# Moving the rounding and splitting of expert weights, and the token codes, in an eight-core kernel of two attentions and two expert layers

### What does this kernel compute?

```python
x = x + attn_a(layernorm(x))     # linear attention: (q @ k.T) @ v, 8 heads, no softmax
x = x + ffn(layernorm(x))        # 8 experts, top 2 by score
x = x + attn_b(layernorm(x))     # softmax attention, 16 heads
x = x + ffn(layernorm(x))

def ffn(x):                      # B, S, D = x.shape; E = 8 experts, hidden 352
    xt = x.reshape(B * S, D)
    scores = xt @ Wg.T
    topk_scores, topk_idx = jax.lax.top_k(scores, 2)
    gate = silu(jnp.einsum('td,ehd->teh', xt, W1))
    up = jnp.einsum('td,ehd->teh', xt, W2)
    y = jnp.einsum('teh,edh->ted', gate * up, W3)
    onehot = jax.nn.one_hot(topk_idx, E, dtype=x.dtype)
    w = jnp.einsum('tke,tk->te', onehot, topk_scores)
    return jnp.einsum('te,ted->td', w, y).reshape(B, S, D)
```

### What does the change do?

In the linear attention ScalarE copies `vk_wo` and `fold` first and rounds the weights behind them. The load of `pack_r` gets a semaphore of its own, and GpSimd writes the token codes of both expert layers in the linear attention as soon as that load is there; both layers read them from kept buffers. The eight rests are subtracted in four places: 3 experts before the top 2 as before, 1 behind the split of the token weights, 1 behind `slot_weight`, 3 behind `weight_at`.

```diff
--- before.py
+++ after.py
@@ -295,6 +295,7 @@
         next_inverted = s.sem("next_inverted")
 
         zeroed = s.sem("zeroed")
+        routing_here = s.sem("routing_here")
         w_here = [s.sem(f"w_here{n}") for n in range(W_CHUNKS)]
         w_high = s.sem("w_high")
 
@@ -314,7 +315,7 @@
             sp.dma_start(first_in.all[:], io["pack_first"]).then_inc(first_here, 16)
             sp.dma_start(c.x[:, CT:, :], io["x"][:, CT:, :]).then_inc(x_in[1], 16)
             sp.dma_start(fold_in.all[:], io["pack_fold"]).then_inc(fold_here, 16)
-            sp.dma_start(c.pack_r.all[:], io["pack_r"]).then_inc(later_in, 16)
+            sp.dma_start(c.pack_r.all[:], io["pack_r"]).then_inc(routing_here, 16)
             for n in range(W_CHUNKS):
                 sp.dma_start(c.w_in[:, w_chunk(n)], io["w_in"][:, w_chunk(n)]).then_inc(w_here[n], 16)
             for e in range(0, E, E // 2):
@@ -323,12 +324,18 @@
             sp.dma_start(c.pack_b.all[:], io["pack_b"]).then_inc(later_in, 16)
             sp.wait_ge(first_here, 16)
             sp.dma_start(c.x_rows[0:1, :], c.ident[0:1, 0:D]).then_inc(later_in, 16)
-            sp.wait_ge(later_in, 16 * 5)
+            sp.wait_ge(routing_here, 16)
+            sp.wait_ge(later_in, 16 * 4)
 
         @block.gpsimd
         def _(pool):
             nc.gpsimd.memset(c.minus_half[:], -0.5).then_inc(zeroed, 1)
             padded.zero(zeroed)
+            pool.wait_ge(routing_here, 16)
+            for tiles, codes in c.token_codes.items():
+                for t in range(tiles):
+                    nc.gpsimd.tensor_scalar(codes[:, t * P:(t + 1) * P], c.pack_r["minus_iota"], -float(tiles), float(t + 1),
+                                            ALU.mult, ALU.add).then_inc(zeroed, 1)
 
         @block.scalar
         def _(act):
@@ -340,14 +347,14 @@
             for u, (lo, hi) in enumerate(HALVES):
                 act.wait_ge(xt_ready, u + 1)
                 nc.scalar.activation(xnt[:, lo * P:hi * P], p_t[u][:], ACT.Copy).then_inc(xnt_ready, 1)
+            act.wait_ge(vkwo_ready, 1)
+            nc.scalar.activation(vk_wo[:], p_fold[:, 1], ACT.Copy).then_inc(vkwo_copied, 1)
+            act.wait_ge(fold_ready, 1)
+            nc.scalar.activation(fold[:], p_fold[:, 2], ACT.Copy).then_inc(fold_copied, 1)
             for n in range(W_CHUNKS):
                 at = w_chunk(n)
                 act.wait_ge(w_here[n], 16)
                 nc.scalar.activation(c.w_high[:, at], c.w_in[:, at], ACT.Copy).then_inc(w_high, 1)
-            act.wait_ge(vkwo_ready, 1)
-            nc.scalar.activation(vk_wo[:], p_fold[:, 1], ACT.Copy).then_inc(vkwo_copied, 1)
-            act.wait_ge(fold_ready, 1)
-            nc.scalar.activation(fold[:], p_fold[:, 2], ACT.Copy).then_inc(fold_copied, 1)
 
             next_norm.root(act, range(0, CT), 1)
             act.wait_ge(next_inverted, 1)
@@ -453,7 +460,7 @@
     WARM_RANK, WARM_TABLE, WARM_GATHER = 1, 2, 1
     PITCH = T + 2
     GROUP = 4
-    W_EARLY = 3
+    W_PARTS = (0, 3, 4, 5, E)
 
     XT_LEAD, HID_LAG, DOWN_LAG, SUM_LAG = 2, 1, 2, 3
     SUM_RING = 3
@@ -492,7 +499,7 @@
         slot_weight = s.sb("slot_weight", [P, ITEMS, 2, CODES], F32R)
         token_at = s.sb("token_at", [P, CODES])
         weight_at = s.sb("weight_at", [P, CODES])
-        token_codes = s.sb("token_codes", [P, T * P])
+        token_codes = c.token_codes[T]
         spread = [s.sb(f"spread{u}", [P, T * P], F32R) for u in range(SUM_RING)]
         x_parts = [s.sb(f"x_parts{u}", [P, 2, P], F32R) for u in range(3)]
         y_parts = [s.sb(f"y_parts{u}", [P, 2, D], F32R) for u in range(SUM_RING)]
@@ -534,7 +541,6 @@
         turn_ready = sem("turn_ready")
         turn_copied = sem("turn_copied")
         y_ready = sem("y_ready")
-        codes_ready = sem("codes_ready")
         x_high = sem("x_high")
         if first:
             pads_zeroed = sem("pads_zeroed")
@@ -587,9 +593,6 @@
                 nc.gpsimd.indirect_dma_start(x_slot[:, j, :], None, x_rows,
                                              bass.IndirectOffsetOnAxis(ap=x_index[:, j:j + 1].bitcast(U32), axis=0)).then_inc(gathered[j % len(gathered)], 16)
 
-            for t in range(T):
-                nc.gpsimd.tensor_scalar(token_codes[:, t * P:(t + 1) * P], c.pack_r["minus_iota"], -float(T), float(t + 1),
-                                        ALU.mult, ALU.add).then_inc(codes_ready, 1)
             pool.wait_ge(x_stored, 32)
             pool.wait_ge(index_ready, 1)
             for j in range(AHEAD):
@@ -649,8 +652,8 @@
             def then(ins):
                 own.wait(own.did(ins))
 
-            def split_weights(lo, hi):
-                for e in range(lo, hi):
+            def split_weights(n):
+                for e in range(*W_PARTS[n:n + 2]):
                     nc.vector.tensor_tensor(c.w_in[:, e].bitcast(F32R), c.w_in[:, e], c.w_high[:, e].bitcast(F32), ALU.subtract).then_inc(w_low, 1)
 
             own.did(nc.vector.memset(minus_round[:], -ROUND))
@@ -663,7 +666,7 @@
             for t in range(HALF, T):
                 norm.apply(c.xn[:, t, :], t).then_inc(xn_ready, 1)
             if first:
-                split_weights(0, W_EARLY)
+                split_weights(0)
             for u, (lo, hi) in enumerate(HALVES):
                 score = p_score[u][:, 0:HALF * E].rearrange("p (t e) -> p t e", t=HALF)
                 dve.wait_ge(scores_ready, u + 1)
@@ -683,6 +686,8 @@
             high, low = (weight_parts[:, n, :].rearrange("p (t k) -> p t k", k=TOP) for n in range(2))
             then(nc.vector.tensor_copy(high, weights))
             own.did(nc.vector.tensor_tensor(low, weights, high.bitcast(F32), ALU.subtract))
+            if first:
+                split_weights(1)
 
             dve.wait_ge(rank_ready, 1)
             rank = p_rank[:, 0:E * PITCH].rearrange("p (e t) -> p t e", e=E)
@@ -707,6 +712,8 @@
                 nc.vector.tensor_tensor(slot_weight[:, :, n, :], in_slot[:],
                                         weight_parts[:, n, :].bitcast(F32).unsqueeze(2).broadcast_to([P, ITEMS, CODES]),
                                         ALU.mult).then_inc(weights_ready, 1)
+            if first:
+                split_weights(2)
 
             dve.wait_ge(table_ready, 1)
             nc.vector.tensor_copy(x_index[:], p_table[:, 0:CODES]).then_inc(index_ready, 1)
@@ -715,13 +722,12 @@
             then(nc.vector.tensor_reduce(experts_over[:], ended[:], axis=AX_X, op=ALU.add))
             nc.vector.tensor_copy(expert[:], experts_over[:]).then_inc(expert_ready, 1)
             own.did(nc.vector.tensor_copy(token_at[:], p_table[:, 0:CODES]))
-            if first:
-                split_weights(W_EARLY, E)
             dve.wait_ge(weight_table_ready, 1)
             then(nc.vector.tensor_copy(weight_at[:], p_weight[:, 0:CODES]))
             nc.vector.tensor_tensor(weight_at[:], weight_at[:], p_weight[:, CODES:2 * CODES], ALU.add).then_inc(weight_at_ready, 1)
-            dve.wait_ge(codes_ready, T)
             dve.wait_ge(weight_at_ready, 1)
+            if first:
+                split_weights(3)
 
             for j in STEPS:
                 nxt = j - 1
@@ -1413,6 +1419,7 @@
         c.pack_first, c.pack_fold, c.pack_r, c.pack_b = (Pack(ctx, nc, name) for name in PACKS)
         c.ident, c.iota = c.pack_first["ident"], c.pack_r["iota"]
         c.w_in, c.w_out = c.sb("w_in", [P, E, 2, HID]), c.sb("w_out", [P, E, HID_PARTS, D])
+        c.token_codes = {tiles: c.sb(f"token_codes{tiles}", [P, tiles * P]) for tiles in (TILES, OWN_TILES)}
         c.w_high = c.sb("w_high", [P, E, 2, HID], F32R)
         c.x_rows = nc.dram_tensor("x_rows", (1 + TILES * P, D), F32, kind="Internal").ap()
         norms = [Norm(nc, c, f"n{n}", TILES) for n in range(3)] + [Norm(nc, c, "n3", OWN_TILES, by_pool=True)]
```

### What did one profiled run look like?

The page is one execution under the profiler, slowest core; times in us unless marked ns, Lnnn a source line. Parts: engine busy times, 40 slices in busy tenths (PEclk is TensorE's granted clock), DMA queues, the critical chain, the costliest instruction groups (busy, mean ns, idle before and its releaser), DMA issues. The chain is left out here.

```text
span 334.6 us, 5807 instructions; the slowest of 8 cores (330.4 to 334.6 us)
## 1 busy us (share of the span) xinstructions
PE 298.6 (89%) x1956; PEld 224.4 (67%) x1956; DVE 233.2 (70%) x603; ACT 162.8 (49%) x337; POOL 60.8 (18%) x73
## 2 busy tenths in 40 slices
PE   8769894999999996687999999999999969799994
PEld 3555481899999994343666666676666535689993
DVE  3637883787777875499888787988970364387882
ACT  2433960333333333579657767676678430234331
POOL 0002228332233100007101103000000023423200
PEclk9978555899999999699999999999999985699999
DMA  7980001211110200001100200110000000301400
GB/s 191 313 294 34 31 0 31 25 26 25 24 25 16 18 2 0 0 1 41 26 0 2 63 2 2 31 35 2 0 2 0 3 31 16 39 19 25 24 2 31
DMA packets 4125, 12.15 MB, mean 36 GB/s; under 512 B 1057, under 2 KB 1698, under 8 KB 3842
## 3 DMA queue, kind: packets, MB, share of 16 engines
q1 hardware_dynamic: 2882, 9.30, 9.6%
q0 software_dynamic: 1216, 2.49, 5.5%
HBM read 9.16 MB, written 1.05 MB: 31 GB/s over the span
## 5 line engine op out<-in xcount | busy, mean ns | idle before, releaser
L1162 DVE TENSOR_REDUCE s_row_max<-s_bank 128x1 f32<-128x512 f32 x128 | 80.6, 684 | 14.0 <-PE s_bank L1291 13.9
L1101 ACT ACTIVATE s_prob<-s_bank 128x512 f32<-128x512 f32 x128 | 68.9, 607 | 30.4 <-PE s_bank L1319 29.8
L1319 PE MATMUL s_bank<-s_q_st,k_pad 128*128 128x256 f32 x256 | 55.2, 305 | 0.8 <-ACT s_whole L1088 0.6
L1319 PEld LDWEIGHTS s_bank<-s_q_st,k_pad 128*128 128x128 f32 x256 | 42.9, 189 | 18.1 <-ACT s_prob L1101 8.5
L587 POOL DMA_INDIRECT f_x_slot<-x_rows,f_x_index x38 | 40.1, 1056 | 78.5 <-ACT f_y_parts L630 53.0
L1291 PE MATMUL s_bank<-k_pad,s_q_st 128*128 128x512 f32 x128 | 52.4, 422 | 1.9 <-DVE s_row_max L1162 1.5
L737 DVE COPY f_turned<-f_bank 128x512 f32<-128x512 f32 (+2 forms) x44 | 27.2, 619 | 31.3 <-PE f_bank L826 26.6
L812 PE MATMUL f_bank<-w_high,f_x_parts 128*128 x152 | 39.8, 347 | 1.0 <-issue 0.9
L618 ACT ACTIVATE hid<-f_bank 128x352 f32<-128x352 f32 x38 | 17.6, 463 | 42.6 <-PE f_bank L812 40.1
L845 PE MATMUL f_bank<-f_spread,f_y_parts 128*128 128x512 f32 (+1 forms) x152 | 37.8, 370 | 0.5 <-DVE f_y_parts L751 0.5
L1332 PE MATMUL s_bank<-s_prob,v_all 128*32 128x256 f32 x512 | 34.3, 385 | 0.4 <-ACT s_prob L1101 0.4
(11 more groups left out here) (158 smaller groups left out, 380.2 us busy)
## 6 DMA issues: line engine op xcount, KB each, us to landing
w_in<-in_w_in SPq DMA_DIRECT2D x2, 1408.0 KB, 13.2
w_out<-in_w_out SPq DMA_DIRECT2D x2, 768.0 KB
k_pad<-s_k_st SPq DMA_DIRECT2D x12, 128.0 KB, 2.4
pack_b<-in_pack_b SPq DMA_DIRECT2D x1, 777.0 KB
f_x_slot<-x_rows,f_x_index POOLq DMA_INDIRECT x38, 2.9
x<-in_x SPq DMA_DIRECT2D x2, 256.0 KB, 4.5
x_rows<-xn SPq DMA_DIRECT2D x2, 256.0 KB, 2.3
pack_first<-in_pack_first SPq DMA_DIRECT2D x1, 320.0 KB, 4.5
```

What stands on the lines that cost most here:

```text
L1101: nc.scalar.activation(prob[n % (2 * GH)][:].rearrange("p a q -> p (a q)"), e_bank(n)[:], ACT.Exp, scale=SCALE).then_inc(exp_done, 1)
L1162: nc.vector.reduce_max(row_max[u % 2][:, t, h, half:half + 1], p_s[n % RING][:], AX_X).then_inc(max_done, 1)
L1319: last = nc.tensor.matmul(e_bank(n)[:, a * UQ:(a + 1) * UQ], k_pad[g % 2][h][:, first:first + P], q_st[g][:, at:at + UQ], start=True, stop ...
```

### How fast was the old version?

| | us |
|---|---|
| median of 3 runs (lowest, highest) | 336.56 (336.04, 336.76) |
| profiled execution, its own time | 336.39 |
| its span on the slowest core | 334.6 |
| spans of the eight cores | 330.4 to 334.6 |

### What was expected?

TensorE, busy nearly without a gap from 58 us on, keeps what three short earlier stretches save or lose: -1.4 + 0.3 - 0.4 + 0.3 - 2.8 - 0.3 = -4.3 us, so 332.3 us, range 330.8 to 334.7.

### What happened to the run time?

The kernel now needs 1.1% less time.

The changed kernel took 333.11 us, the kernel before 336.66 us in the same rounds: ratio 0.9887, 95% interval 0.9859 to 0.9915, so 1.1% faster. Its profiled execution took 333.07 us.

The account below looks back on a forecast made before the run.

Parts of the forecast that it names:

- The main cause that it named: First expert layer: GpSimd's first gather, 5.01 us against 1.07 in the second feed-forward, is held up by VectorE's five rests.
- The gather: First gather to first transposes: without the five rests beside the gather, 2.8 us less; these stay if it is first-use cost.
- The path: TensorE's first transpose waits for the last rests, gains 1.5 us; the second no longer waits for rows, about 1.3 more.
- The fold: First attention: with the fold copy ahead of it, ScalarE's rounding until 21.10 no longer holds the product: 1.4 us less.
- +0.3 us for the codes beside it: First attention: GpSimd writes 12 code tiles of 0.58 us while VectorE adds key-value biases: estimated 0.3 us more.
- The step that took the 1.4 us of one core for all: First attention: product ready at 19.60, rounding until 21.10; behind the fold copy it no longer holds it, 1.4 us less.
- The step on what ends the stage: End of first attention: rounding ends near 26.5, into the next norm's root, but the last TensorE work seems to end it.
- Start of the routing: First feed-forward: norm and three early rests lose some 0.4 us without GpSimd's 4.62 us of code writes beside them.
- The rest put into a wait of 0.52 us: Routing of the first feed-forward: one rest goes into a wait of 0.52 us, costing 0.3 us more.
- The rest put into a wait of 0.94 us: Routing of the first feed-forward: the next rest fits a wait of 0.94 us and costs nothing.
- The second expert layer: Second feed-forward: it loses its token code writes, 0.3 us less.

### Why was the prediction right on the whole, and where its terms were off?

The kernel was forecast at 332.3 us from 336.56, with 330.8 to 334.7 as the range; it took 333.11 us. The main cause that it named is one of the two that the runs show, each worth some 2.5 us on the median core: five weight-rest subtractions ran on VectorE beside GpSimd's first indirect gather and held it up (5.01 us instead of 1.15), and ScalarE rounded weights ahead of the copies for the fold. The second was named too, but taken as half as large as it was.

**The gather, forecast -2.8 us, measured -2.4 us (median of the cores, slot index to first expert product 10.39 to 8.03 us).** This is the largest term, and the cause is shown. With only the rests moved the first gather took 1.14 us instead of 5.01, and this stretch 8.34 us; with only the codes moved, or only the fold, the gather stayed at 5.0. With three of the rests put back beside it, it took 3.42 us, ending 1.03 us after the last subtraction. So the end of this overlap is the cause of this term, and with the fold below, which gave as much, of the measured gain.

Which part of VectorE's work does this was not foreseen. Copies from PSUM that began 0.08 us ahead of the first gather, as the subtractions had, left it at 1.15 us. The same three subtractions, begun 0.03 us behind the start of the gather and with a short wait between them, left it at 1.16 us; so did compares with one operand from SBUF, begun as late. For later gathers the order decides: the 23 that began 0.04 to 0.27 us ahead of an unbroken run of subtractions took their usual 0.94 us, and each of the 65 that began inside a subtraction ended 0.82 us after it. Each that began inside a compare ended 0.81 or 0.91 us after that compare, and the 24 that began inside a copy from PSUM were not delayed. The Trainium skill, page "SBUF — State Buffer", section "Who interferes with whom", says that VectorE and GpSimd share a port pair that is locked for a whole instruction, and that a VectorE instruction with two SBUF inputs contends with GpSimd instructions that read SBUF. The later gathers agree with it (1.16 to 1.63 us inside a subtraction, 0.94 beside none). Two points differ, and there the measurement decides: the first gather was held across the borders of five instructions (5.01 us) and of three (3.42 us), and the page infers that such subtractions leave the writing of DMA descriptors alone, while this indirect DMA was held. Why the first gather waits for a whole run stays open.

The term was sized on the one core whose rows were read: there the stretch was 11.11 us before, and 8.26 on the slowest core after, 2.85 us less, as forecast. The other seven cores had taken 10.16 to 10.50 us, so the median gained 0.5 us less. The path is the one foreseen: the first transpose starts 0.10 us after the last rest ends, at 52.46 us on the slowest core, the second follows 0.83 us later without a wait for its rows, and the first expert product starts at 54.26 us.

**The fold, forecast -1.4 us and +0.3 us for the codes beside it, together -1.1; measured -2.6 us from the first bias add to the next stage (18.4 to 15.8 us, median of the cores).** With the rounding of the weights behind the fold copy, the time from masked product to fold became 2.0 us on every core; before, it lay between 2.05 and 5.03 us, depending on when the second half of the weights landed against the product. The step that took the 1.4 us of one core for all, and for the whole of the loss, was wrong twice. Before the change the copy of the value-key product waited 0.09 to 2.86 us for the rounding, median 1.8. And on five of the eight cores, the one that was read among them, the fold was slower behind that wait too: TensorE had been idle for 1.7 us on that core, its granted clock went from 1.00 to the lower level (0.50 from 21 us on), and copy to fold copy took 1.57 us, where it is 1.08 with the clock at 1.00 in the changed kernel. The step on what ends the stage was wrong as well: it said the last TensorE work. In the changed kernel ScalarE's norm root, late behind 4.98 us of rounding, ends it: on the slowest core the root waits for the rounding until 27.69, the last ScalarE instruction ends at 30.07 and the next stage starts at 30.41, while TensorE's last work ended at 28.45. Fold copy to next stage is 7.77 to 7.80 us on all cores, where it had ranged from 7.24 to 8.47. The 0.3 us for the codes fell in another place: each bias add kept its 0.42 us, and the two norms of four tiles took 1.25 and 1.39 us on the slowest core instead of 1.11 each. That this delays the stage isn't shown: the median core began its bias adds at 12.62 us, but with the fold alone moved, and no codes, at 12.71.

**Start of the routing, forecast -0.4 us, measured -0.45.** With the codes alone moved, layer start to top 2 went from 4.43 to 3.98 us. **The rest put into a wait of 0.52 us, forecast +0.3 us, measured +0.2 with the rests alone and +0.36 in the changed kernel** (top 2 to ranks 4.06 to 4.42). **The rest put into a wait of 0.94 us cost nothing**, as forecast: ranks to slot index 7.29 and 7.18 us. **The second expert layer, forecast -0.3 us, measured -0.34** (9.84 to 9.50 us).

**Gained more inside, and shown less at the end.** By spans, the median of the cores gained 4.35 us (333.7 to 329.35). That this is so near the 4.3 us forecast is luck in part: the fold gave 1.5 us more than forecast, the gather 0.4 less, the bias adds began 0.5 us later, and the stretch to the second expert layer took 0.5 us more. The metric is the slowest core, though, and that gained 3.3 us (334.6 to 331.3). Two things lie between. At the border of the first expert layer and the softmax attention, where TensorE has no work for over 4 us, the granted clock falls to the lower level (0.5, that is 1.2 of 2.4 GHz) and comes back at times that differ from core to core; the stretch from the end of the slots to the second expert layer took 139.5 to 139.8 us before and 139.3 to 141.8 after. Two cores of the same execution, core 0 and then core 4, which ended the slots 0.17 us apart (columns: window, its length, busy time of the engines, then PEclk, the granted clock, DMA share and GB/s):

```profile
126.00:130.00 4.00, 0.00 (x0) 0.00 (x0) 3.24 (x20) 1.95 (x6) 0.00 (x0) 0.56 0.00 0
130.00:134.00 4.00, 3.61 (x10) 2.29 (x11) 1.29 (x5) 1.19 (x2) 0.89 (x3) 0.50 0.00 0
134.00:138.00 4.00, 4.00 (x13) 2.10 (x12) 1.86 (x3) 1.92 (x3) 0.00 (x0) 0.66 0.00 0
```

```profile
126.00:130.00 4.00, 0.00 (x0) 0.00 (x0) 3.40 (x21) 1.95 (x6) 0.00 (x0) 0.61 0.00 0
130.00:134.00 4.00, 3.45 (x11) 2.31 (x12) 1.29 (x5) 1.19 (x2) 0.89 (x3) 0.54 0.00 0
134.00:138.00 4.00, 4.00 (x24) 2.96 (x22) 2.33 (x4) 2.86 (x5) 0.00 (x0) 1.00 0.00 0
```

Core 0 stays at half clock through most of 134 to 138 us and gets 13 matmuls done there, core 4 is back at full clock and gets 24. Core 0 reached the second expert layer at 265.34 us, core 4 at 263.16. Both cores run the same program, so this is not work that the change added; whether the earlier start makes the long dips more frequent is open, since one profile of each kernel doesn't tell. Second, the slowest core of the changed kernel began its bias adds at 14.15 us, 1.5 us behind the median, with the granted clock at 0.57 in the stretch from 12 to 16 us; the slowest core of before began at 12.65. Such a late start is seen in kernels without the moved codes too (14.23 us with the fold alone), so it isn't put down to the change.

### What carries over to other kernels?

Look at what VectorE is doing when a GpSimd-issued DMA begins. Here a run of subtractions with both operands in SBUF, begun 0.08 us ahead, stretched the first gather from 1.15 to 5.01 us, and later gathers were delayed by subtractions and compares but not by copies from PSUM. Moving the work into VectorE's waits behind the gather cured it, but letting the gather start first, 0.03 us ahead, with the same subtractions beside it and a short wait before each, did more: 6.83 us from index to first product instead of 8.03, because the work then also ended early. Which of the two did it for the first gather, the order or the waits, was not tried apart; for later gathers order was enough. When two inputs must meet at one wait, shortening one alone brings little: with the gather short and the rests late, the same stretch took 10 us. And take a term of a forecast from all cores, not from the slowest one: the stretch from masked product to fold, which holds a wait that depends on the landing of a DMA, ranged from 2.05 to 5.03 us in one execution.

### What did the runs show of the hardware?

- A first gather begun 0.08 us into subtractions without gaps ended 1.01 us (five of them) and 1.03 us (three) after the last. Begun 0.03 us ahead of three subtractions with waits between them it took 1.16 us.
- A later gather begun inside a subtraction ended 0.82 us after that one had ended (65 of 65, 1.16 to 1.63 us long). Begun 0.04 to 0.27 us ahead of a run of them it took its usual 0.94 or 0.95 us (23 of 23), though they ran beside it.
- A later gather begun inside a 128x1024 compare with one operand from SBUF took up to 1.31 us; begun inside a 128x512 copy from PSUM it took 0.94 or 0.95 us (24 of 24).
- Twelve GpSimd writes of 128x128 beside the norms took 4.44 us, and the norms of four tiles 1.25 and 1.39 us instead of 1.11 on the slowest core; bias adds with one operand from PSUM beside them kept 0.42 us.
